# The buffer of transposed features, laid out feature by feature

**Trace summary.** The page is one execution under the profiler, slowest core; times in us unless marked ns, Lnnn a source line. Parts: engine busy times, 40 slices in busy tenths (PEclk is TensorE's granted clock), DMA queues, the critical chain, the costliest instruction groups (busy, mean ns, idle before and its releaser), DMA issues.

```text
span 435.4 us, 14609 instructions
## 1 busy us (share of the span) xinstructions
PE 364.4 (84%) x6336; PEld 334.9 (77%) x6336; DVE 274.4 (63%) x814; ACT 186.1 (43%) x249; POOL 250.5 (58%) x263
## 2 busy tenths in 40 slices
PE   1797885557998999979997999899998999799336
PEld 1687674556888998969896988799898989798235
DVE  4799993158654984669375964498368926682011
ACT  2364451514436452645254533644364625562112
POOL 6777777778767775577727772777557770000000
PEclk9979999788999899999999999989998999999759
DMA  7777731664327531564246522662156324300310
GB/s 179 197 201 211 192 98 53 180 152 132 87 59 208 135 94 47 177 131 105 68 151 127 118 72 71 178 137 82 47 187 142 99 56 144 89 14 5 123 35 0
DMA packets 38069, 49.88 MB, mean 115 GB/s; under 512 B 18343, under 2 KB 30119, under 8 KB 38006
## 3 DMA queue, kind: packets, MB, share of 16 engines
q1 hardware_dynamic: 28550, 31.99, 23.8%
q0 software_dynamic: 8192, 16.79, 18.3%
q10 hardware_dynamic: 1264, 0.17, 0.2%
HBM read 38.44 MB, written 10.49 MB: 112 GB/s over the span
## 4 chain that ended last, share of the span: by engine, by line
PE 56%; DMA 25%; DVE 11%; issue 4%; ACT 3%; SPq 1%; DVEq 0%
DMA idsb<-in_ids_t_dram 18%; PE turned L389 14%; PE dot_ps L416 11%; PE turned L391 11%; DVE onehot L584 8%; PE h_ps L422 6%; PE h_ps L423 4%; PE h_ps L424 4%; DMA work<-in_W_top_dram 3%; PE turned L401 3%; PE h_ps L462 2%; DMA gram<-work 1%; DVE tab_lo L562 1%; DMA work<-in_tbl_dram 1%; SPq L242 1%
## 5 line engine op out<-in xcount | busy, mean ns | idle before, releaser
L370 POOL DMA_INDIRECT emb<-in_tbl_dram,ids_sb x256 | 249.8, 976 | 107.2 <-issue 75.3
L584 DVE TENSOR_SCALAR onehot<-idsb,rowid 125x256 fp32r<-125x256 int32 x736 | 222.7, 377 | 53.9 <-DMA idsb<-in_ids_t_dram 39.7
L389 PE MATMUL turned<-onehot,tab_hi 125*128 125x256 f32 x736 | 207.0, 315 | 42.8 <-DVE onehot L584 35.6
L391 PE MATMUL turned<-onehot,tab_lo 125*128 125x256 f32 x736 | 194.7, 292 | 0.0
L389 PEld LDWEIGHTS turned<-onehot,tab_hi 125*128 125x128 f32 x736 | 147.1, 200 | 56.3 <-issue 26.1
L391 PEld LDWEIGHTS turned<-onehot,tab_lo 125*128 125x128 f32 x736 | 148.2, 201 | 0.0
L497 ACT COPY emb_t<-turned 128x256 f32<-128x256 f32 x83 | 56.9, 685 | 109.1 <-PE turned L391 109.1
L502 ACT COPY emb_t<-turned 128x512 f32<-128x512 f32 x64 | 79.3, 1277 | 0.1
L416 PE MATMUL dot_ps<-emb_t 128*27 128x27 f32 x4096 | 55.5, 194 | 9.9 <-issue 8.2
L416 PEld LDWEIGHTS dot_ps<-emb_t 128*27 128x27 f32 x4096 | 46.2, 106 | 20.7 <-issue 10.4
L422 PE MATMUL h_ps<-z_hi,w_hi 128*128 128x256 f32 (+1 forms) x96 | 30.7, 320 | 14.6 <-DVE z_lo L600 14.4
(11 more groups left out here) (29 smaller groups left out, 182.3 us busy)
## 6 DMA issues: line engine op xcount, KB each, us to landing
idsb<-in_ids_t_dram SPq DMA_DIRECT2D x88, 125.0 KB
gram<-work SPq DMA_DIRECT2D x8, 864.0 KB, 4.1
emb<-in_tbl_dram,ids_sb POOLq DMA_INDIRECT x256
work<-in_tbl_dram SPq DMA_DIRECT2D x9, 448.0 KB
gram<-work SPq DMA_DIRECT2D x8, 416.0 KB, 5.2
work<-gram SPq DMA_DIRECT2D x83, 27.0 KB
work<-in_tbl_dram SPq DMA_DIRECT2D x2, 560.0 KB
work<-in_W_top_dram SPq DMA_DIRECT2D x4, 256.0 KB, 2.7
```

The source lines that it names most:

```text
L370: nc.gpsimd.indirect_dma_start(out=emb[:, t, n, :], out_offset=None, in_=tables[f], in_offset=bass.IndirectOffsetOnAxis(ap=ids_sb[:, T * m ...
L389: nc.tensor.matmul(bank[:, 0:MACRO], tab_hi[0:RP, CHUNK0[n] + k, :], onehot[0:RP, c % RING, :], start=(k == 0), stop=False)
L391: nc.tensor.matmul(bank[:, 0:MACRO], tab_lo[0:RP, CHUNK0[n] + k, :], onehot[0:RP, c % RING, :], start=False, stop=(k == KTS[n] - 1)).then_ ...
L584: nc.vector.tensor_scalar(onehot[0:RP, c % RING, :], idsb[0:RP, u % NIDS, :], rowid[KTS[n]][0:RP, k:k + 1], None, ALU.is_equal).then_inc(o ...
```

**Starting point.**

- median of three runs: 435.78 us
- the profiled execution: 437.21 us
- its span in the trace: 435.4 us
- mean granted TensorE clock: 0.945 of full speed
- TensorE busy: 364.4 us (84%)
- VectorE busy: 274.4 us (63%)
- GpSimd busy: 250.5 us (58%)
- ScalarE busy: 186.1 us (43%)
- the chain that ended last: TensorE 56%, DMA 25%, VectorE 11%, issue 4%, ScalarE 3%

**Task.**

```python
e = jnp.stack([tbl_0[ids[:, 0]], tbl_1[ids[:, 1]], ...], axis=1)   # (2048, 27, 128)
dot = jnp.einsum('bnd,bmd->bnm', e, e)
z = dot.reshape(2048, 27 * 27)[:, idx]       # the 351 pairs below the diagonal
h = jnp.concatenate([z, dense_ctx], axis=1)  # 351 + 16
h = jnp.maximum(h @ W_top1 + b_top1, 0.0)    # 367 x 512
h = jnp.maximum(h @ W_top2 + b_top2, 0.0)    # 512 x 256
y = h @ W_top3                               # 256 x 1
```

**Modification.**

`emb_t` was stored as 256 samples of 27 features in each partition and is now stored as 27 features of 256 samples; `emb_early` likewise. The 27 words that a product reads for one sample were adjacent and now lie 256 words (1,024 bytes) apart. ScalarE's copies wrote words 27 words (108 bytes) apart and now write runs of 256 (a one-hot feature) or 4 runs of 128 (four gathered features). The arithmetic, the instructions, their order and all waits are the same.

```diff
--- before.py
+++ after.py
@@ -129,7 +129,7 @@
         rowid = {k: sb(f"rowid{k}", [P, k], fp32) for k in sorted(set(KTS))}
         ident = sb("ident", [P, P], fp32)
         emb = sb("emb", [P, T, NP, D], fp32)
-        emb_t = sb("emb_t", [D, MACRO, NF], fp32)
+        emb_t = sb("emb_t", [D, NF, MACRO], fp32)
         tab_hi = sb("tab_hi", [P, NCH, D], f32r)
         tab_lo = sb("tab_lo", [P, NCH, D], f32r)
         onehot = sb("onehot", [P, RING, MACRO], f32r)
@@ -139,7 +139,7 @@
         h1_hi = sb("h1_hi", [P, H1C, MACRO], f32r)
         h1_lo = sb("h1_lo", [P, H1C, MACRO], f32r)
 
-        with nc.sbuf_tensor("emb_early", [P, MACRO, EARLY], fp32) as held:
+        with nc.sbuf_tensor("emb_early", [P, EARLY, MACRO], fp32) as held:
             emb_early = held
         w1_hi = sb("w1_hi", [P, NZ, H1], f32r)
         w1_lo = sb("w1_lo", [P, NZ, H1], f32r)
@@ -412,7 +412,7 @@
                     wait(pe, dot_out[q], T * m + t)
                 for g in range(half * GB // 2, (half + 1) * GB // 2):
                     for s in range(S):
-                        one = emb_t[:, t * P + (q * GB + g) * S + s, :]
+                        one = emb_t[:, :, t * P + (q * GB + g) * S + s]
                         last = nc.tensor.matmul(dot_ps[q][ROW * s:ROW * s + NF, g * NF:(g + 1) * NF], one, one,
                                                 start=True, stop=True)
                 if half == 1:
@@ -493,13 +493,13 @@
             def onehot_out(m, n):
 
                 act.wait_ge(onehot_used, chunk(m, n) + KTS[n])
-                dst = emb_early[:, :, n] if m == 1 and n < EARLY else emb_t[:, :, NP + n]
+                dst = emb_early[:, n, :] if m == 1 and n < EARLY else emb_t[:, NP + n, :]
                 nc.scalar.copy(dst, turned[USE[("U", m, n)] % NTB][:, 0:MACRO]).then_inc(turned_out, 1)
 
             def rows_out(m, t, b):
 
                 act.wait_ge(rows_full, T * NB * m + NB * t + b + 1)
-                nc.scalar.copy(emb_t[:, t * P:(t + 1) * P, 4 * b:4 * b + 4].rearrange("d p f -> d f p"),
+                nc.scalar.copy(emb_t[:, 4 * b:4 * b + 4, t * P:(t + 1) * P],
                                turned[USE[("R", m, t, b)] % NTB][:, :].rearrange("d (q p) -> d q p", p=P)
                                ).then_inc(turned_out, 1)
 
@@ -627,7 +627,7 @@
                 if step == ("D", 0, 1, 1, 1):
 
                     dve.wait_ge(dot_full, T * NQ)
-                    nc.vector.tensor_copy(emb_t[:, :, NP:NP + EARLY], emb_early[:, :, :]).then_inc(early_moved, 1)
+                    nc.vector.tensor_copy(emb_t[:, NP:NP + EARLY, :], emb_early[:, :, :]).then_inc(early_moved, 1)
```

**Estimate beforehand.** The prediction took TensorE to bound the kernel and added 43 us for slower products and subtracted 8 us for faster copies: 436 + 43 - 8 = 471, rounded to 470 us, with a range of 425 to 525 us.

**Outcome.** Run time went up by 17.5%.

| | before | after |
|---|---|---|
| median of four runs | 435.99 us | 512.32 us |
| range | 434.21 to 436.54 us | 510.82 to 512.84 us |
| the profiled execution | 437.21 us | 512.2 us |
| its span | 435.4 us | 510.4 us |
| mean granted TensorE clock | 0.945 | 0.956 |

The ratio is 1.175 (95% interval 1.171 to 1.180): 76.3 us slower, where 34 us slower was forecast, and inside the range of 425 to 525 us. Each engine executes the same number of instructions as before. The 2,048 products, one for each sample, stand in the traces as 4,096 matmul records; a half is 64 records, and where the text counts products it counts records.

The account below looks back on a forecast made before the run.

Parts of the forecast that it names:

- TensorE bounds the kernel: In a steady stretch of 47 us TensorE is busy 43.4 us, VectorE 32, GpSimd 30, ScalarE 22; TensorE's products lose.
- All 64 halves of products lie on the path: Products on TensorE, between the dense layers: all 64 halves, about 0.67 us each, lie on the path; little is absorbed.
- A product that reads a word at a time takes twice as long: TensorE's products: strided reads double their time, 64 times 0.67, 43 us more; judged from ScalarE's strided write, 1.8 times as long.
- The faster copies bring 8 us: ScalarE's copies save some 63 us of its time, little on the path; TensorE's matmuls waited 7 us; gain 8 us.
- The way to the other side: Products on TensorE: issue or array sets their rate, stride costs nothing, about 428 us; chance of faster by over 0.5%: 0.22.

**Why the prediction was wrong in size and right in direction.**

**Main cause.** The kernel became 76.3 us slower because the small products on the bounding TensorE (4,096 matmul records) were busy 138.3 us instead of 55.5 us. Of these 82.8 us, 66.6 come from the distance of 1,024 bytes between the words of a product: with the rows of the buffer padded from 256 to 260 words, which makes the distance 1,040 bytes, and nothing else changed, the products were busy 71.6 us and the kernel took 445.78 us instead of 512.32 (on different occasions, between which the kernel before differed by 3 us). The other 16.2 us are the price of reading words that do not lie side by side: with the words 16 bytes apart the products were busy 71.8 us and the kernel took 446.35 us. These two kernels were 7 to 8 us slower than the kernel before, which took 438.87 us beside them; part of the 16.2 us was absorbed.

The 66.6 us are not all TensorE's own reading. In the first macro tile no activation of the dense layers runs beside the products; there they were busy 12.7 us after the change and 8.3 with rows of 260 words, 4.4 us more. In each of the other seven they were busy 17.9 us on average against 9.0, 8.9 us more. At the first tile's difference all eight would have made 35 us, so about 31 of the 66.6 us came only where the dense layers stand between the products. No run took the activations away, so this share is read from the traces and not shown by itself. The products of the first macro tile, after the change and with rows of 260 words (stretch, its length, busy us of PE and of PEld, granted clock, DMA share, GB/s):

```profile
60.00:110.00 50.00, 12.70 (x512) 12.51 (x512) 0.86 0.47 125
60.00:95.00 35.00, 8.28 (x512) 7.77 (x512) 0.90 0.47 124
```

**TensorE bounds the kernel, and the slower side of the change is there.** Right. TensorE's busy time rose by 82.7 us and the span by 75.0.

**All 64 halves of products lie on the path, little is absorbed.** Nearly right. 7.7 us of TensorE's idle time went away (71.0 to 63.3 us), about a tenth of the 82.8 us. All of it lay before products: TensorE's idle time there went from 9.9 to 1.0 us. In the timeline of the kernel before, TensorE paused for 0.85 us after 108 products of two halves in a row, with nothing awaited that the profile shows.

```profile
212.99 1.39 PE L416 MATMUL dot_ps<-emb_t 128*27 128x27 f32 x108
...
215.23 0.35 PE L416 MATMUL dot_ps<-emb_t 128*27 128x27 f32 x20 [0.85 <-issue]
```

Such pauses were 8.2 us before. After the change two halves, 128 products, run through in 4.31 us without one, and no matmul of the products waits for issue any more. In between, the pauses shrank as the products grew: 5.4 us at 71.6 us of products, 2.9 at 80.3, 1.7 at 97.3.

**A product that reads a word at a time takes twice as long, which costs 43 us.** This is the step that failed: the term was mis-sized, 43 us where the products cost 82.8. The factor is 2.5 by busy time (138.3 / 55.5) and over 3 for a half on the chain (0.67 to between 2.16 and 2.31 us). It was put together from ScalarE's strided writes, 1.8 times as long, as if a gap had one price. It has at least two, and the runs part them: a factor of 1.3 (71.7 / 55.5) for a gap of 16 or 1,040 bytes, and another of 1.9 (138.3 / 71.7) for 1,024 bytes. With only the first, the forecast of 43 us would have been far too high; with both it was far too low. Writes by ScalarE 108 bytes apart say nothing on what 27 reads do that are all 1,024 bytes apart. The base was off too. The 0.67 us were read as the time of a half of 64 products, but that piece of the chain holds 51; the half takes 0.74 us in the timeline, and other halves more, so the products were busy 55.5 us in all and not 43. At the same factor that would have made 55 us.

The Trainium skill, "SBUF — State Buffer", section "Door 1: The DMA port swizzle", states that SBUF has lines of 16 bytes, and that an access needs a second hit in a line to run at full rate. The 16-byte and the 1,040-byte distance, which cost 71.8 and 71.6 us of products, agree with it. By that rule alone 1,028 and 1,024 bytes would cost the same, and the products took 80.3 and 138.3 us; here the measurement decides.

**The faster copies bring 8 us.** Wrong. With the copies written in runs and both operands of a product read in runs, the kernel took 437.79 us beside 437.81 for the kernel before (0.9995, 0.996 to 1.003). The copies were as fast as expected (685 to 373 ns, 1,277 to 588), and TensorE's 7.1 us of waiting for them were gone; but its wait for VectorE's one-hots went from 35.6 to 42.0 us. The one-hots were the next limit, so the sum of the two waits stayed (42.8 and 42.1 us). A wait that one engine ends last says what comes last, not what is gained when it goes. After the change 7.7 us of idle time did go, close to the forecast 8, but by luck: they went before the products, while the idle time before the one-hot matmuls stayed at 42.9 us.

**The way to the other side: the products' rate is set by issue or by the array, so the stride costs nothing and the kernel takes 428 us.** It failed cleanly. With one operand at 1,024 bytes the products were busy 97.3 us (stationary) and 96.6 (moving), beside 54.4 with none: each operand's reads cost 42 to 43 us, and the two add up to the 83.9 us that both cost together.

**What to carry to other kernels.**

When a layout is turned round, look at the distance in bytes between the words that one operand of TensorE reads; if it is 1,024, pad the row by 16 bytes first (here 512.3 to 445.8 us for four words a row). Adjacent words were still better: the kernel before took 438.9 us beside the padded one. Then ask whether the side that gains from the new layout was a bound at all: here 57 us less of ScalarE's busy time (186.1 to 129.3, with the copies alone changed) bought nothing, since another wait stood behind the one that went. And where a writer and a reader want opposite layouts, a run of four words can satisfy the writer fully (373 ns, as with runs of 256) and cost the reader only the first price, 16 us of products.

**What the runs showed of the hardware that was not expected.**

Words 1,024 bytes apart are not just far apart. TensorE's products of 27 such words took 138.3 us where the same at 1,040 bytes took 71.6; at 1,028 bytes 80.3. Only the distances of 4, 16, 1,024, 1,028 and 1,040 bytes were tried, so whether other powers of two share this is open.

TensorE and ScalarE slow each other down. These rows are from the timeline of the kernel after (start us, us, engine, line, operation, count, [idle before]). In the first 6.27 us of products ScalarE does nothing, as the 6.42 us of idle time before its copy show; in the last two rows an activation runs beside them. The granted clock is 1.00 in both stretches.

```profile
65.61 6.27 PE L416 MATMUL dot_ps<-emb_t 128*27 128x27 f32 x256 [0.46 <-ACT emb_t L497]
...
71.98 0.88 ACT L515 COPY work<-dot_ps 128x432 f32<-128x432 f32 x1 [6.42 <-issue]
...
237.27 4.31 PE L416 MATMUL dot_ps<-emb_t 128*27 128x27 f32 x128
...
237.38 4.19 ACT L530 ACTIVATE h_hi<-h_ps 128x256 fp32r<-128x256 f32 x1 [1.38 <-PE h_ps L424]
```

One matmul record takes 24 ns in the first stretch (6.27 us for 256) and 34 ns in the second (4.31 us for 128). VectorE's one-hots and GpSimd's gathers ran during the first as well.

During such reads other engines are held up. ScalarE's activation of 256 columns went from 385 to 2,144 ns on average, and most often ended about when the products beside it did; with one operand in runs it was 803 or 864 ns, and 387 ns at 1,040 bytes. The one-hots on VectorE, which read and write SBUF alone, are slower too in the kernel after: their median stayed at 344 ns, but the mean went from 377 to 449 and the longest from 555 to 2,630.

```profile
L584 DVE TENSOR_SCALAR onehot<-idsb,rowid x736: 311/344/2630, 8.3 to 455.9; 125x256 fp32r<-125x256 int32 x184
```

(The line is from the view of one source line: min, median and max ns, first and last start.) The Trainium skill, "SBUF — State Buffer", section "Who interferes with whom", says that PE and ACT never wait on anyone. Here ScalarE does, by a factor of over 5, and so does TensorE (34 ns for a matmul record instead of 24), so the measurement decides. That all these reads and writes meet in one part of the memory would fit, but no run looked at it by itself. By waits the delay of ScalarE cost this kernel little: TensorE's idle time before the dense layers' matmuls (L422), for `h_lo`, went from 0.9 to 2.6 us, since the delayed activation ran beside products that TensorE had to do anyway. What those products lost by it is counted above, some 31 us.
